# Self-attention with its value and output projections in one block, and the values multiplied as float32

### What is the reference?

```python
x = x + xattn(layernorm(x), ctx, ...)      # 512 queries on 8192 context rows
# the part that the change touches:
y = layernorm(x)                           # 512 x 512 for one batch
q, k, v = y @ Wq, y @ Wk, y @ Wv           # 16 heads of 64
scores = einsum('bqhd,bkhd->bhqk', q, k) * 64 ** -0.5
attn = softmax(scores, axis=-1)
out = einsum('bhqk,bkhd->bqhd', attn, v).reshape(b, s, 1024)
x = x + out @ Wo + bo
x = x + experts(layernorm(x))              # routed, 8 experts
```

### What was edited?

The value projection leaves `self_projections` and is placed into `self_attention`: five of its eight tiles ahead of the first head, three within it. A value tile now holds, for a pair of heads, 64 columns of values, 64 of ones, 64 of values. ScalarE writes each exponential once, as float32, and TensorE multiplies it with values and ones together in four full float32 products of 128 columns by 512. Half of the 128 output rows are the head's outputs, already transposed for the output projection, the other half are 64 copies of its sums. ScalarE copies both out; the sums of two heads make a tile of 128x512, which VectorE inverts with `reciprocal` in two halves of 256 columns, one after each head, and multiplies the outputs of the pair with. ScalarE and VectorE split the result in two parts. The row of maxima is no longer negated (the constant that it meets is). The output weights are split during heads 3 to 10, and the output projection ends the same block, around the last head's value products. GpSimd adds the output bias to the residual. The diff, cut to its core:

```diff
-    VOUT = ROWS * SH * SD // BANK
+    VOUT = 0
...
-                        wk = weights[:, i % 2, k]
+                        wk = weights[i % 2][:, k]
...
-            nc.vector.memset(v[:, :, :, SD:], 1.0)
...
+        def outputs_at(n):
+            return slice(n % 2 * SD, (n % 2 + 1) * SD)
+        def sums_at(n):
+            return slice((1 - n % 2) * SD, (2 - n % 2) * SD)
+        def bank_of(entry):
+            return R + entry % RING
...
+            nc.gpsimd.memset(v[:, :, :, SD:2 * SD], 1.0).then_inc(s["unit"], 1)
+            for n in range(SH):
+                if WFIRST <= n < WFIRST + KW:
+                    pool.wait_ge(s["w_hi"], n - WFIRST + 1)
+                    nc.gpsimd.tensor_tensor(w_lo[:, n - WFIRST], raw(n - WFIRST), w_hi[:, n - WFIRST].bitcast(F32), ALU.subtract
+                                            ).then_inc(s["w_lo"], 1)
+                if n == SH - ROWS:
+                    pool.wait_ge(s["early"], 16 * len(early))
+                if SH - ROWS <= n:
+                    nc.gpsimd.tensor_tensor(g["x"][:, n - SH + ROWS, :], g["x"][:, n - SH + ROWS, :], bias, ALU.add).then_inc(s["biased"], 1)
...
+            def project_values(n):
+                bank = n if n < QB else O
+                if n > QB:
+                    pe.wait_ge(s["vread"], n)
+                count = 0
+                for x, weights in ((x_hi, wv_hi), (x_lo, wv_hi), (x_hi, wv_lo)):
+                    for k in range(KT):
+                        last = nc.tensor.matmul(g["ps"][:, bank, :], x[:, k, n % QB * P:(n % QB + 1) * P],
+                                                weights[:, k, n // QB * BANK:(n // QB + 1) * BANK], start=(count == 0), stop=(count == 3 * KT - 1))
+                        count += 1
+                last.then_inc(s["vprod"], 1)
...
+            def values(n, t):
+                if t == 0:
+                    if n >= 1:
+                        pe.wait_ge(s["kept"], 2 * n)
+                    else:
+                        pe.wait_ge(s["unit"], 1)
+                        pe.wait_ge(s["vread"], VOUT)
+                pe.wait_ge(s["p"], n * NG + t + 1)
+                at = n % 2 * SD
+                for c in range(2):
+                    last = nc.tensor.matmul(g["ps"][:, O, :], v[:, 2 * t + c, n // 2, at:at + P], m["p"][:, n % 2 * NG + t, c * BANK:(c + 1) * BANK],
+                                            start=(t == 0 and c == 0), stop=(t == NG - 1 and c == 1))
+                last.then_inc(s["pv"], 1)
+            def project_outputs(t, chunks):
+                for k in chunks:
+                    for i, (part, weights) in enumerate(((outs_hi, w_hi), (outs_lo, w_hi), (outs_hi, w_lo))):
+                        last = nc.tensor.matmul(g["ps"][:, Y[t], :], part[:, k, t * P:(t + 1) * P], weights[:, k, :],
+                                                start=(k == 0 and i == 0), stop=(k == KW - 1 and i == 2))
+                if KW - 1 in chunks:
+                    last.then_inc(s["prod"], 1)
...
+            project_values(0)
+            project_values(1)
+            for qb in range(QB - 1):
+                max_product(0, qb)
+            project_values(2)
+            max_product(0, QB - 1)
+            project_values(3)
+            turn_maxima(0)
+            project_values(4)
+            for n in range(SH):
...
+                    project_values(5)
+                if n + 1 < SH:
+                    max_product(n + 1, QB - 1)
...
+                if n == 0:
+                    project_values(6)
+                if n + 1 < SH:
+                    turn_maxima(n + 1)
+                if n > 0:
+                    values(n - 1, 1)
+                else:
+                    project_values(7)
...
+            pe.wait_ge(s["w_lo"], KW)
+            pe.wait_ge(s["o_lo"], PAIRS - 2)
+            pe.wait_ge(s["ring_out"], SH * PER)
+            for t in (0, 1):
+                project_outputs(t, range(0, KW - 2))
             for t in range(NG):
-                values(n, n % 4, t)
-            entry = ring_base(n) + 1
-            turn_output(n - 1, entry, entry % BANKS)
-            turn_output(n, entry + 1, (entry + 1) % BANKS)
+                values(SH - 1, t)
+            pe.wait_ge(s["p"], SH * NG)
+            for t in (2, 3):
+                project_outputs(t, range(0, KW - 2))
+            pe.wait_ge(s["o_lo"], PAIRS - 1)
+            for t in range(ROWS):
+                project_outputs(t, [KW - 2])
+            pe.wait_ge(s["o_lo"], PAIRS)
+            for t in range(ROWS):
+                project_outputs(t, [KW - 1])
...
+            def exps(n, t):
+                act.wait_ge(s["scored"], n * NG + t + 1)
+                if n > 1:
+                    act.wait_ge(s["pv"], (n - 1) * NG)
+                nc.scalar.activation(m["p"][:, n % 2 * NG + t, :], g["ps"][:, 2 * t:2 * t + 2, :].rearrange("p a c -> p (a c)"),
+                                     ACT.Exp, scale=SCALE).then_inc(s["p"], 1)
+            def keep_outputs(n):
+                pair, at = n // 2, outputs_at(n)
+                act.wait_ge(s["pv"], (n + 1) * NG)
+                if pair >= KEPT:
+                    act.wait_ge(s["o_lo"], pair + 1 - KEPT)
+                nc.scalar.copy(m["o"][at, pair % KEPT, :], g["ps"][at, O, :]).then_inc(s["kept"], 1)
+                if pair >= 2:
+                    act.wait_ge(s["o"], pair - 1)
+                nc.scalar.copy(m["den"][at, pair % 2, :], g["ps"][sums_at(n), O, :]).then_inc(s["kept"], 1)
+            def outputs_hi(pair):
+                act.wait_ge(s["o"], pair + 1)
+                nc.scalar.copy(outs_hi[:, pair, :], m["o"][:, pair % KEPT, :]).then_inc(s["o_hi"], 1)
+            def read_values(n):
+                act.wait_ge(s["vprod"], n + 1)
+                heads = v[:, n % QB, n // QB * (PAIRS // 2):(n // QB + 1) * (PAIRS // 2), :].rearrange("p a (b d) -> p a b d", d=SD)
+                nc.scalar.copy(heads[:, :, 0:3:2, :], g["ps"][:, n if n < QB else O, :].rearrange("p (a b d) -> p a b d", b=2, d=SD)
+                               ).then_inc(s["vread"], 1)
+            for n in range(QB):
+                read_values(n)
+            read_values(4)
+            for n in range(SH):
+                if n >= 2:
+                    keep_outputs(n - 2)
+                exps(n, 0)
+                if n == 0:
+                    read_values(5)
+                if n >= 5 and n % 2:
+                    outputs_hi((n - 5) // 2)
+                exps(n, 1)
+                if n == 0:
+                    read_values(6)
+                    read_values(7)
+                if WFIRST <= n < WFIRST + KW:
+                    act.wait_ge(s["early"], 16 * len(early))
+                    nc.scalar.copy(w_hi[:, n - WFIRST], raw(n - WFIRST)).then_inc(s["w_hi"], 1)
+            keep_outputs(SH - 2)
+            outputs_hi(PAIRS - 2)
+            keep_outputs(SH - 1)
+            outputs_hi(PAIRS - 1)
...
+            def invert(pair, half):
+                at = slice(half * HALF, (half + 1) * HALF)
+                dve.wait_ge(s["kept"], 4 * pair + 4)
+                nc.vector.reciprocal(m["den"][:, pair % 2, at], m["den"][:, pair % 2, at]).then_inc(s["inv"], 1)
+            def divide(pair):
+                dve.wait_ge(s["inv"], 2 * pair + 2)
+                nc.vector.tensor_tensor(m["o"][:, pair % KEPT, :], m["o"][:, pair % KEPT, :], m["den"][:, pair % 2, :], ALU.mult).then_inc(s["o"], 1)
+            def outputs_lo(pair):
+                dve.wait_ge(s["o_hi"], pair + 1)
+                nc.vector.tensor_tensor(outs_lo[:, pair, :], m["o"][:, pair % KEPT, :], outs_hi[:, pair, :].bitcast(F32), ALU.subtract
+                                        ).then_inc(s["o_lo"], 1)
+            def accumulate(t):
+                dve.wait_ge(s["prod"], t + 1)
+                nc.vector.tensor_tensor(g["x"][:, t, :], g["ps"][:, Y[t], :], g["x"][:, t, :], ALU.add).then_inc(s["added"], 1)
+                dve.wait_ge(s["added"], t + 1)
+                nc.vector.bn_stats(g["stats"][:, t, :], g["x"][:, t, :]).then_inc(s["stats"], 1)
+                dve.wait_ge(s["stats"], t + 1)
+                nc.vector.bn_aggr(g["moments"][:, t, :], g["stats"][:, t, :])
...
+                        read_max(n + 1, qb)
+                    read_row(n + 1)
+                if n >= 3:
+                    invert((n - 3) // 2, 1 - n % 2)
+                if n >= 4 and n % 2 == 0:
+                    divide((n - 4) // 2)
+                elif n >= 5:
+                    outputs_lo((n - 5) // 2)
+            invert(PAIRS - 2, 1)
+            divide(PAIRS - 2)
+            outputs_lo(PAIRS - 2)
+            invert(PAIRS - 1, 0)
+            invert(PAIRS - 1, 1)
+            divide(PAIRS - 1)
+            outputs_lo(PAIRS - 1)
+            dve.wait_ge(s["biased"], ROWS)
+            for t in range(ROWS):
+                accumulate(t)
```

(229 more changed lines are left out.)

25 lines of the change are left out of this document (3 added, 22 removed).

### Where does the old version spend its time?

The page is one execution under the profiler, slowest core; times in us unless marked ns, Lnnn a source line. Parts: engine busy times, 40 slices in busy tenths (PEclk is TensorE's granted clock), DMA queues, the critical chain, the costliest instruction groups (busy, mean ns, idle before and its releaser), DMA issues. The chain is left out here.

```text
span 1872.3 us, 24619 instructions; the slowest of 8 cores (1859.0 to 1872.3 us)
## 1 busy us (share of the span) xinstructions
PE 1717.4 (92%) x9270; PEld 1015.5 (54%) x9270; DVE 1191.1 (64%) x1284; ACT 978.4 (52%) x1565; POOL 841.0 (45%) x399
## 2 busy tenths in 40 slices
PE   7999799999999999999999999996969982599999
PEld 5778577763333333333333333335846662478887
DVE  5866424436777667777777777525447745577776
ACT  3433233336666666666666666672325521266665
POOL 0100000008988899999999999960026511000000
PEclk9999899999999999999999999997989995799999
DMA  8999897658545443455454544402543406079995
GB/s 270 265 283 266 249 241 191 171 145 174 124 106 121 109 107 89 96 114 123 107 124 106 119 96 98 99 1 109 205 101 102 119 1 202 6 237 329 332 327 196
DMA packets 170954, 293.10 MB, mean 157 GB/s; under 512 B 14098, under 2 KB 92562, under 8 KB 157586
## 3 DMA queue, kind: packets, MB, share of 16 engines
q1 hardware_dynamic: 170836, 291.53, 57.8%
HBM read 230.32 MB, written 61.16 MB: 156 GB/s over the span
## 5 line engine op out<-in xcount | busy, mean ns | idle before, releaser
L777 DVE CUSTOM_DVE_ANT_0 ps<-ps,xa_bias 128x2048 f32<-128x2048 f32 x256 | 588.7, 2300 | 264.0 <-PE ps L595 264.0
L765 POOL TENSOR_TENSOR xa_sums<-xa_p,xa_sums 128x1024 f32<-128x1024 f32 x294 | 698.9, 2377 | 76.2 <-ACT xa_p L744 39.7
L744 ACT ACTIVATE xa_p<-ps 128x512 f32<-128x512 f32 x1024 | 543.8, 599 | 263.9 <-PE ps L638 259.7
L654 PE MATMUL ps<-xa_p,xa_v 128*32 128x512 f32 x2048 | 376.6, 611 | 0.0
L656 PE MATMUL ps<-xa_p,xa_ones 128*32 128x512 f32 x704 | 372.1, 611 | 0.0
L638 PE MATMUL ps<-xa_q,xa_k 98*128 98x512 f32 x1024 | 347.5, 439 | 1.0 <-ACT xa_q L714 0.7
L638 PEld LDWEIGHTS ps<-xa_q,xa_k 98*128 98x128 f32 x1024 | 167.7, 189 | 265.7 <-ACT xa_p L744 222.2
L765 POOL TENSOR_TENSOR xa_sums<-xa_p 128x1024 f32<-128x1024 f32 x16 | 38.1, 2380 | 367.4 <-ACT xa_p L744 367.1
L595 PE MATMUL ps<-xa_km,xa_qm 32*128 32x512 f32 x1024 | 130.0, 496 | 25.7 <-DVE xa_mx L777 25.7
L1569 DVE TENSOR_TENSOR ex_w_lo<-m_parts,ex_w_hi 128x2048 fp32r<-128x2048 f32 x64 | 146.0, 2282 | 2.2 <-ACT ex_w_hi L1542 2.2
L675 PE MATMUL ps<-w_wv_hi,xa_k 128*128 128x512 f32 x480 | 124.3, 402 | 12.6 <-DVE xa_k L794 12.6
(11 more groups left out here) (214 smaller groups left out, 2339.0 us busy)
## 6 DMA issues: line engine op xcount, KB each, us to landing
m_parts<-in_w_gate_up SPq DMA_DIRECT2D x64, 1024.0 KB, 8.7
xa_k<-scr_k SPq DMA_DIRECT2D x192, 256.0 KB
c_raw<-in_ctx SPq DMA_DIRECT2D x31, 1024.0 KB, 10.7
xa_km<-scr_k SPq DMA_DIRECT2D x64, 256.0 KB, 6.0
xa_v<-scr_v SPq DMA_DIRECT2D x32, 512.0 KB, 9.1
scr_k<-proj_khi SPq DMA_DIRECT2D x15, 1024.0 KB, 8.7
scr_k<-proj_klo SPq DMA_DIRECT2D x15, 1024.0 KB, 13.7
scr_v<-xa_p SPq DMA_DIRECT2D x15, 1024.0 KB, 7.8
```

The lines of the kernel that those rows point to most:

```text
L654: nc.tensor.matmul(g["ps"][j * XD:(j + 1) * XD, O, :], m["v"][:, n % 2, tile, :], weights(n, tile), start=(group == 0), stop=(tile + 3 >= ...
L744: nc.scalar.activation(m["p"][:, pair % RING, tile % 2 * BANK:(tile % 2 + 1) * BANK], g["ps"][:, SCORES + slot_of["score", n, tile] % SBAN ...
L765: nc.gpsimd.tensor_tensor(mine, m["p"][:, pair % RING, :], mine if i > 1 else m["p"][:, (n * PAIRS + on_pool[n][0]) % RING, :], ALU.add).t ...
L777: nc.vector.tensor_tensor_reduce(out=products, in0=products, in1=m["bias"][:, c].rearrange("p r x -> p (r x)"), scale=1.0, scalar=-3.0e38, ...
```

### How fast was the old version?

| | |
|---|---|
| median of three runs | 1894.27 us |
| the profiled execution's own time | 1874.04 us |
| its span in the trace | 1872.3 us |
| spans of the eight cores | 1859.0 to 1872.3 us |
| TensorE busy | 1717.4 us (92%) |
| VectorE busy | 1191.1 us (64%) |
| ScalarE busy | 978.4 us (52%) |
| GpSimd busy | 841.0 us (45%) |

### What did the forecast say?

TensorE was taken to bound self-attention; 47, 6, 18, 13, 14 heads of 7.4, a last of 5.5, 25 and 5 us made 223 instead of 248.5. From runs of 1876 to 1913 us it expected 1862, range 1840 to 1886.

### What happened to the run time?

Change in run time: -1.5%.

The median of ten runs is 1857.74 us after the change and 1895.9 us before it. In some executions, before and after, the cores of one die show a lower granted clock and a longer span; the others stand in the ratio 0.9848 (95% interval 0.9775 to 0.9921): faster by about 1.5%, which leaves open whether 2% is reached.

A forecast was written before the change was run, and what follows sets the result against it.

The forecast's parts named there:

- The pace of the heads: In self-attention's head loop, TensorE sets the pace; a head takes 7.4 us after 7.54, gaining about 2 us in all.
- The start: Start of self-attention: 47 us queries and keys, 6 for stores and block change, 18 for five value tiles, 13 first head.
- The end: End of self-attention: 25 us for the output projection around the last values, 5 for the last sums and moments.
- The total: Self-attention with its queries and keys takes 223 us instead of 248.5, a gain of 25, giving 1862 us overall.
- the likeliest case: Whole kernel: a time within 2% of the one before the change, chance 0.75.
- VectorE's room: In each head, VectorE has some 2.5 us left beside four maxima of 0.68 us, a row copy and a multiplication.
- The way to the other side: In the heads, a reciprocal so long that VectorE sets the pace; a slower kernel had chance 0.08.
- The price of the danger: In the heads, at 5 us for each half of the reciprocal: 10.5 us a head, about 1915 us in total.

### Why was the prediction right in its sum, and where a step was off?

The main cause of the gain is the two ends of self-attention, where TensorE had been waiting. Over the eight cores the stretch from the last product for queries and keys to the next normalisation fell from 201.9 to 174.65 us, by 27.25 us. With the value projection put back ahead of the block and the output projection put back behind the last head, everything else as changed, it took 197.65 us: 23.0 of the 27.25 us are gone. In the 4.25 us that are left the heads have 2.55 us (117.55 us from the first to the last scores before the change, 115.0 us in that run). The wait ahead of the first scores has 2.85 us, as the first head's loads no longer stand behind VectorE's filling of a row of the keys, which the rows show and no run tests alone; the end is 1.05 us longer.

- **The pace of the heads.** Forecast was that TensorE sets it before and after, that a head falls from 7.54 to about 7.4 us, and that the heads gain about 2 us in all. It fell to 7.39 us (twelve heads in 88.7 us, TensorE busy throughout). Its price for a float32 product of 128 by 512, 0.86 us worked out from eight instructions of 128 columns, held: eight instructions of 512 columns, four products, took 3.60 us. The four cost 0.7 us more than the twelve split products that they replace, and the transposition of the outputs that falls away (1.0 us) outweighs that. The 2.55 us above are the forecast gain of about 2.
- **The start.** Forecast were 47 us for queries and keys, 6 for stores and the change of block, 18 for five value tiles with the first maxima and 13 for the first head. Measured were 45.5, 4.5, 17.9 and, from the first scores at 1362.4 to the second head's at 1374.65, 12.2 us. The terms were a little high, the reason was right, though the earlier start of the loads was no part of it: with the value projection alone put back ahead of the block the stretch took 182.35 us, 7.7 us more, and TensorE again stood still for 6.96 us until the first keys had landed.
- **The end.** Forecast were 25 us of output products around the last values and 5 for the last sums; between 1483.6 and 1514.0 us lie 30.4 us. With the output projection and the split of its weights alone put behind the last head, the stretch took 190.55 us, 15.9 us more, and TensorE had 1.02 us of work in the 11.5 us of division and splitting. Of its wait about 6.7 us belong to the division and 5.0 to the split of the weights, which the change moved into the heads.
- **The total.** Forecast were 25 us of gain and 1862 us; the stretch gave 27.25 us and the median is 1857.74 us. The gain was reasoned; that the median came so close is in part luck. 1862 us with a gain of 25 takes a start of 1887 us, while the ten runs before the change have a median of 1895.9 (1870.2 to 1957.86), and the two medians lie 38.2 us apart, of which the stretch accounts for 27.25. The ratio 0.9848 (0.9775 to 0.9921) is a gain within its interval, and within 2% as the likeliest case had it, though the interval reaches to 2.25%.
- **The step that was off: VectorE's room.** The way to the other side was an inversion so long that VectorE would set the pace, and the prediction gave it some 2.5 us in each head before that happens. A half took 1.75 us, so the danger did not come. But the room was somewhat over-sized: with both halves in one instruction of 3.35 us behind every second head, two heads took 15.95 instead of 14.78 us and the stretch 180.6 instead of 174.65 us. A step longer by 1.60 us cost 1.17, so a half may take about 2.2 us (an estimate, 1.75 and 0.43), not 2.5. The term counted VectorE's busy time against TensorE's head, but the four maxima must also lie between the products that feed them and the transposition that reads them. The denominators cost nothing because they are inverted in halves. The price of the danger does not add up either: with 2.5 us of room a half of 5 us makes a head of 9.9 us (7.4 and 2.5), not 10.5, and fifteen such heads make some 1900 us, not 1915.

The Trainium skill, in "FP8 and Floating Point Precision", section "TensorE Precision Notes", says that a true float32 product makes four passes through the array. The trace after the change agrees: 0.86 us for a float32 product beside 0.227 us for one of the split products is a factor of 3.8.

### What carries over to other kernels?

When an engine is busy throughout in the loop, look for the gain at the ends of the loop: put products that need nothing new under the loads of the first step and under the last step's division, in one block, rather than in blocks of their own. Here that was worth 23 of 27 us, and the reworked loop 2.5. An engine off the path has less room than the difference of busy times, because its work has to fit between what feeds it and what waits for it; a long instruction in its stream can be cut into pieces that fit, as the halves were here.

### What did the runs show of the hardware that was not expected?

VectorE's inversion has a price by column that small ones hide. With 4 columns it took 170 ns, as long as another operation of VectorE on 4 columns in the layer normalisation; with 256 columns it took 1748 ns and with 512 columns 3352 ns, so 6.3 ns for each further column (1604 divided by 256), while a maximum over 512 columns took 686 ns in all.

The Trainium skill, in "VectorE: DVE Perf Modes", section "First, the fixed hardware budget", says that the reciprocal is an iterative division with a repeat count of 8. That it costs several steps for each column agrees with these runs; eight steps at the 0.96 GHz of the same page's section "Specifications" would be an estimate of 8.3 ns for a column; 6.3 ns is what was measured, and the measurement decides.

Behind 4.59 us without products the value tiles began at the lower of TensorE's two clock levels, 1.2 GHz (granted clock 0.50 from 1343 to 1349 us): the first eight products took 3.75 us, where eight such products took 1.98 us at the full clock in the trace before the change.
